# A state-space mixer and sparse FFN layer: another order of the engines in the scan and at its seam, and a weight scaled in place

### Which function is being tuned?

```python
h = _layernorm(x) * (1 + ca) + sa
zxbcdt = h @ in_proj_w.T                      # z 1024, xBC 1280, dt 16
dt = softplus(dt + dt_bias)
xBC = silu(conv4(xBC))                        # x 1024, B 128, C 128
dA_cs = cumsum(dt * -exp(A_log))              # within a chunk
Y_diag = einsum(C, B, tril(exp(seg)), x * dt)
Y_off = einsum(C, carried_state, exp(dA_cs))
y = (Y_diag + Y_off + x * D_skip) * silu(z)
y = y * rsqrt(mean(y * y) + EPS) * norm_w
x = x + ga * (y @ out_proj_w.T)
# then x = x + gb * ffn(_layernorm(x) * (1 + cb) + sb)
```

### What was edited?

In the last block the softplus comes right after the first convolution, the sums after product 5 and the table turns after products 8, 9, 10 and 12, on two pairs of banks. DVE writes the high and low part of each sum into the tables before they are turned, so that ACT only copies them. `out_proj_w` is loaded whole, scaled in place ahead of the last block, rounded by ACT in four pieces and its low part made by DVE in place at the end. In the scan, the skip product goes from GpSimd to ACT (8 scaled copies, `dx` in two buffers), GpSimd fades and weighs before it inverts the deviation, and the sum of squares is three adds instead of one reduce.

```diff
+        table_bank = [[ps[:, 6, :], ps[:, 7, :]], turn_bank]
...
-                pool.wait_ge(sem("dt_turned"), NB + 1)
+                pool.wait_ge(sem("mod_product"), 6)
...
-                for t in range(3):
-                    pool.dma_start(wo_raw[:, t, :], w_out[t]).then_inc(sem("wo_first"), 16)
-                for t in range(0, CT, 2):
-                    pool.wait_ge(sem("wo_high"), t + 1)
-                    pool.tensor_tensor(mx.wo_l[:, t, :], wo_s[:, 0, :], mx.wo_h[:, t, :], ALU.subtract)\
-                        .then_inc(sem("wo_split_even"), 1)
+                pool.dma_start(wo_f[:, :, :], w_out.rearrange("t p d -> p t d")).then_inc(sem("wo_loaded"), 16)
...
-                    for lo in (0, 32):
-                        dve.tensor_copy(by_row[:, :, lo:lo + NCH], sums.rearrange("p c h -> p h c"))
-                        dve.tensor_tensor(by_col[:, :, lo + NH:lo + 2 * NH], log_dt, sums, ALU.subtract)
+                    dve.tensor_tensor(d, ln, turn_bank[0][:, 0:NC], ALU.subtract).then_inc(sem("sums_high"), 1)
+                    dve.wait_ge(sem("sums_high"), 1)
+                    dve.tensor_tensor(by_row[:, :, 32:32 + NCH], sums.rearrange("p c h -> p h c"),
+                                      by_row_r[:, :, 0:NCH].bitcast(F32), ALU.subtract).then_inc(sem("rows_placed"), 1)
...
+                def scale_weights():
...
+                    for t in range(CT):
+                        ins = dve.scalar_tensor_tensor(out=wo_f[:, t, :], in0=wo_f[:, t, :], scalar=nw[:, t:t + 1],
+                                                       in1=modrow[:, 2, :], op0=ALU.mult, op1=ALU.mult)
+                    ins.then_inc(sem("wo_scaled"), 1)
...
+                def low_weights(k):
...
+                    dve.wait_ge(sem("wo_high"), k + 1)
+                    dve.tensor_tensor(mx.wo_l[:, 2 * k:2 * k + 2, :], wo_f[:, 2 * k:2 * k + 2, :],
+                                      mx.wo_h[:, 2 * k:2 * k + 2, :], ALU.subtract)
...
+                        if not has_next and t == 0:
+                            add_dt_bias(b)
+                            softplus_exponent()
+                            softplus_ratio()
+                            softplus_end()
+                        if not has_next and t == 2:
+                            place_sums()
...
+                scale_weights()
                 block_body(NB - 1, False, None)
-                weights_out()
+                for k in range(CT // 2):
+                    low_weights(k)
...
+                    lag = 3 if has_next else 5
                     for j in range(NJ):
                         evacuate(b, j)
-                        if 3 <= j < 3 + NXBC:
-                            activate(b, j - 3)
+                        if not has_next and j == 2:
+                            softplus_logs()
+                        if lag <= j < lag + NXBC:
+                            activate(b, j - lag)
...
+                            decays()
+                        if not has_next and j in (9, 10, 11, 13):
+                            keep_table((9, 10, 11, 13).index(j))
+                        if not has_next and j in (12, 14, 15, 16):
+                            round_out((12, 14, 15, 16).index(j))
...
-                        if not has_next and j == 14:
+                        if not has_next and j == 5:
...
-                        if not has_next and j >= 15:
-                            turn_table(j - 15)
+                        if not has_next and j in (8, 9, 10, 12):
+                            turn_table((8, 9, 10, 12).index(j))
...
                     if prev:
                         invert_rms(c - 1)
-                    if prev:
-                        invert(c - 1, 1 - r)
                     if nxt:
                         fade(c + 1)
                         weigh_left(c + 1, 1 - r)
+                    if prev:
+                        invert(c - 1, 1 - r)
...
-                    if nxt:
-                        pool.wait_ge(sem("gated"), c + 1)
-                        skip_part(c + 1, 1 - r)
...
-                    dve.tensor_reduce(ysum[:, :], ysq[:, :, :].rearrange("p t l -> p l t"), AX.X, ALU.add)\
+                    for level, n in enumerate((CT // 2, CT // 4)):
+                        dve.tensor_tensor(ysq[:, 0:n, :], ysq[:, 0:n, :], ysq[:, n:2 * n, :], ALU.add)\
+                           .then_inc(sem("squares_step"), 1)
+                        dve.wait_ge(sem("squares_step"), c * 2 + level + 1)
+                    dve.tensor_tensor(ysum[:, :], ysq[:, 0, :], ysq[:, 1, :], ALU.add)\
                        .then_inc(sem("squares_summed"), 1)
...
+                def skip_part(c, r):
+
+                    act.wait_ge(sem(f"xbc_loaded{r}"), turn(c, r) * 16 + 16)
+                    if not (isinstance(c, int) and c <= 1):
+                        act.wait_ge(sem("gated"), c - 1)
+                    for t in range(CT):
+                        last = act.activation(dx[:, r, t, :], xz[:, r, t, :], ACT.Copy, scale=mx.dskip[:, t:t + 1])
+                    last.then_inc(sem("dx_made"), 1)
...
                     if nxt:
+                        skip_part(c + 1, 1 - r)
                         keep_x(c + 1, 1 - r)
                         keep_b(c + 1)
```

More of the change, by code:

```diff
@@ L87, in __init__ @@
     def __init__(self, nc, sb):
+        self.wo_l = sb("wo_l", [P, CT, D], F32R)
+        self.wo_l_at = nc.sbuf_top
         self.wo_h = sb("wo_h", [P, CT, D], F32R)
         self.wo_h_at = nc.sbuf_top
-        self.wo_l = sb("wo_l", [P, CT, D], F32R)
-        self.wo_l_at = nc.sbuf_top
         self.seg_rows = sb("seg_rows", [P, NH, P], F32R)
@@ L123, in build @@
         after = sb("after", [P, P])
-        keep_low = sb("keep_low", [P, 2])
         ones = sb("ones", [P, P])
@@ L149, in build @@
             project_stage(nc, sem, sb, ps, x, w_in, w_out, conv_w, conv_b, dt_bias, a_log, d_skip, norm_w, c, w_mod,
-                          xz_dram, ident, upto, after, keep_low, ones, neghalf, eps, modrow, modcol, dt, mx,
+                          xz_dram, ident, upto, after, ones, neghalf, eps, modrow, modcol, dt, mx,
                           over, g_at)
@@ L215, in project_stage @@
 def project_stage(nc, sem, sb0, ps, x, w_in, w_out, conv_w, conv_b, dt_bias, a_log, d_skip, norm_w, c, w_mod,
-                  xz_dram, ident, upto, after, keep_low, ones, neghalf, eps, modrow, modcol, dt, mx, over, steps_at):
+                  xz_dram, ident, upto, after, ones, neghalf, eps, modrow, modcol, dt, mx, over, steps_at):
     with ExitStack() as st:
@@ L224, in project_stage @@
         raw = over("win_raw", [P, 2, KT, WP], tables_at)
-        dtT = over("dtT", [P, TB], tables_at + 2 * KT * WP * 4)
+        dtT = over("dtT", [P, TB], mx.decays_at)
         hT_h = over("hT_h", [P, 2, KT, TB], steps_at, F32R)
         hT_l = over("hT_l", [P, 2, KT, TB], steps_at + 2 * KT * TB * 4, F32R)
[L229 to L232, removed]
+        wm = over("wm", [P, 2, KT, D], mx.wo_l_at)
+        wo_f = over("wo_f", [P, CT, D], mx.wo_l_at)
+        xblk = over("xblk", [P, TT, D], mx.wo_h_at)
+        xn = over("xn", [P, 2, D], mx.wo_h_at + TT * D * 4)
+        hT = over("hT", [P, 2, D], mx.wo_h_at + (TT + 2) * D * 4)
         xraw = sb("xraw", [P, NXBC, TAPS - 1 + TB])
@@ L240, in project_stage @@
         csilu = sb("csilu", [P, KT])
-        cwide = over("cwide", [P, KT, P], mx.decays_at)
+        cwide = over("cwide", [P, KT, P], tables_at + 2 * KT * WP * 4)
         nw = sb("nw", [P, CT])
@@ L249, in project_stage @@
         dA = over("dA", [P, NC], steps_at + 2 * KT * TB * 4)[:, :]
-        wo_raw = over("wo_raw", [P, 3, D], steps_at + 2 * KT * TB * 4 + NC * 4)
-        wo_s = conv
         by_row = over("by_row", [P, NH, P], mx.seg_rows_at)
         by_col = over("by_col", [P, NCH, P], mx.seg_cols_at)
+        by_row_r = over("by_row_r", [P, NH, P], mx.seg_rows_at, F32R)
+        by_col_r = over("by_col_r", [P, NCH, P], mx.seg_cols_at, F32R)
         idle = sb("idle", [P, 1])
@@ L320, in _ @@
                                    pattern=[[-1, P]], channel_multiplier=1).then_inc(sem("const_made"), 1)
[L321 to L328, removed]
                 pool.affine_select(out=upto[:, :], in_=ones[:, :], compare_op=ALU.is_ge, fill=0.0, base=0,
@@ L374, in _ @@
                                    pattern=[[0, 16], [-2, 64]], channel_multiplier=1).then_inc(sem("tables_blank"), 1)
-                pool.wait_ge(sem("product_ready"), (NB - 1) * NJ + 1)
-                for t in range(3):
-                    pool.dma_start(wo_raw[:, t, :], w_out[t]).then_inc(sem("wo_first"), 16)
-                for t in range(0, CT, 2):
-                    pool.wait_ge(sem("wo_high"), t + 1)
-                    pool.tensor_tensor(mx.wo_l[:, t, :], wo_s[:, 0, :], mx.wo_h[:, t, :], ALU.subtract)\
-                        .then_inc(sem("wo_split_even"), 1)
+                pool.dma_start(wo_f[:, :, :], w_out.rearrange("t p d -> p t d")).then_inc(sem("wo_loaded"), 16)
```

(109 more changed lines are left out.)

### What did one profiled run look like?

One profiled execution on the slowest core, in us unless ns is written; L12 is line 12 of the kernel. 1 busy time (PEld: TensorE's weight loads), 2 busy tenths in 40 slices (PEclk: granted clock), 3 DMA queues, 4 the chain that ended last, 5 costly groups with the idle time before them and its releaser, 6 DMA issues. The chain is left out here.

```text
span 1150.5 us, 14799 instructions
## 1 busy us (share of the span) xinstructions
PE 1048.1 (91%) x4886; PEld 822.8 (72%) x4886; DVE 797.8 (69%) x1114; ACT 403.8 (35%) x681; POOL 200.0 (17%) x207
## 2 busy tenths in 40 slices
PE   5999999997688888888876899999999999999998
PEld 2767888875465666565655788888888888888886
DVE  4764948396488888889854566847576775847576
ACT  3442525245344443534333332313232232323221
POOL 1100000211346464645430000000000000000000
PEclk8999999999799999999987999999999999999999
DMA  5761333234334343334275020303135230302001
GB/s 186 228 205 43 106 96 109 64 101 128 123 101 133 100 132 107 131 117 132 91 229 210 19 74 0 109 0 109 35 110 184 70 112 0 109 0 91 0 1 74
DMA packets 74927, 114.25 MB, mean 99 GB/s; under 512 B 5201, under 2 KB 46161, under 8 KB 74897
## 3 DMA queue, kind: packets, MB, share of 16 engines
q1 hardware_dynamic: 65632, 87.66, 23.7%
q0 software_dynamic: 8544, 24.91, 6.8%
q10 hardware_dynamic: 720, 1.31, 0.4%
HBM read 78.20 MB, written 35.65 MB: 99 GB/s over the span
## 5 line engine op out<-in xcount | busy, mean ns | idle before, releaser
L79 PE MATMUL ps<-gT_h,gu_h 128*128 128x512 f32 x512 | 201.1, 393 | 10.3 <-DVE gu_l L1481 6.8
L80 PE MATMUL ps<-gT_l,gu_h 128*128 128x512 f32 x512 | 200.6, 392 | 0.0
L81 PE MATMUL ps<-gT_h,gu_l 128*128 128x512 f32 x512 | 200.4, 391 | 0.0
L1549 DVE TENSOR_TENSOR hid<-sg,ps 128x512 f32<-128x512 f32 x64 | 43.8, 686 | 144.1 <-PE ps L81 95.8
L79 PE MATMUL ps<-hT_h,win_h 128*128 128x512 f32 (+1 forms) x304 | 125.1, 411 | 7.0 <-ACT xraw L621 4.1
L80 PE MATMUL ps<-hT_l,win_h 128*128 128x512 f32 (+1 forms) x304 | 122.3, 402 | 0.0
L81 PE MATMUL ps<-hT_h,win_l 128*128 128x512 f32 (+1 forms) x304 | 121.1, 398 | 0.0
L79 PEld LDWEIGHTS ps<-gT_h,gu_h 128*128 128x128 f32 x512 | 97.0, 189 | 31.4 <-issue 7.1
L81 PEld LDWEIGHTS ps<-gT_h,gu_l 128*128 128x128 f32 x512 | 97.0, 189 | 20.3
L80 PEld LDWEIGHTS ps<-gT_l,gu_h 128*128 128x128 f32 x512 | 97.1, 190 | 20.1
L79 PE MATMUL ps<-dn_h,hs_h 128*128 128x512 f32 x256 | 100.0, 391 | 2.0 <-DVE hs_l L1531 2.0
(11 more groups left out here) (191 smaller groups left out, 1872.9 us busy)
## 6 DMA issues: line engine op xcount, KB each, us to landing
xz_scratch<-stage SPq DMA_DIRECT2D x72, 256.0 KB, 2.3
ffn_raw<-w_gu SPq DMA_DIRECT2D x32, 512.0 KB, 3.4
xz<-xz_scratch SPq DMA_DIRECT2D x16, 640.0 KB, 3.9
xz<-xz_scratch SPq DMA_DIRECT2D x16, 512.0 KB, 3.6
ffn_raw<-w_down SPq DMA_DIRECT2D x16, 512.0 KB, 4.3
win_raw<-w_in SPq DMA_DIRECT2D x8, 580.0 KB, 4.9
xblk<-x POOLq DMA_DIRECT2D x4, 1024.0 KB, 7.7
wm<-w_mod POOLq DMA_DIRECT2D x4, 1024.0 KB, 6.2
```

The lines of the kernel that those rows point to most:

```text
L79: pe.matmul(out, lh, rh, start=(start and i == 0), stop=False)
L80: pe.matmul(out, lh, rl, start=False, stop=False)
L81: last = pe.matmul(out, ll, rh, start=False, stop=(stop and i == n - 1))
L1549: dve.tensor_tensor(hid[:, j, :], sg[:, j % 2, :], up_bank[j % 2], ALU.mult)\
```

### How fast was the old version?

| what | value |
|---|---|
| median of 3 | 1152.82 us |
| the profiled execution's own time; its span | 1152.52 us; 1150.5 us |
| PE, DVE, ACT, GpSimd busy | 1048.1 (91%), 797.8 (69%), 403.8 (35%), 200.0 us (17%) |
| idle before states product (L1305), by GpSimd's `xdl` (L998) | 28.4 us |
| decay mask L1054, DVE | 64 x 963 ns |
| granted TensorE clock, mean | 0.966 of full speed |

### What was predicted before the run?

The prediction saw PE idle at the seam and, in an 18.5 us scan chunk, DVE busy 15.9 and PE 16.6 us. It summed 10 us (seam) + 21 us (scan) = 31 us, from 1152.8 to 1122 us, range 1108 to 1138.

### What happened to the run time?

Run time went down by 5.0%.

The changed kernel takes 1096.11 us (median of its runs) against 1152.78 us: the ratio is 0.9504, with a 95% interval of 0.9485 to 0.9523. The median is over four runs, of which one was disturbed (2668.67 us); the ratio leaves it out, and the other three are 1094.71, 1095.37 and 1096.85 us, so that their own median is 0.7 us lower. The profiled execution took 1094.71 us, its span is 1093.1 us.

What follows compares the result with a forecast made beforehand.

Steps and rivals of the forecast that it cites:

- the scan term: In the scan: 3 us of DVE time saved a chunk, counted as 1.4 us for each of 15 chunks, 21 us.
- The delay: In each scan chunk: GpSimd inverts later, so centred rows come about 1 us later and PE's turn, exponentials and state wait.
- The removal of the skip product: In the scan: GpSimd's 2.88 us product moved to ACT gives back 1.4 us on DVE's first mask pair.
- The gating multiply: In the scan: DVE's last gating multiply, 1.82 us beside GpSimd's fade, comes near 0.7, saving 1.1 us a chunk.
- The adds: In the scan: the sum of squares, 1.97 us, becomes adds over 512, 256 and 128 elements, near 1.4, saving 0.5.
- ScalarE's load: In the scan: ACT gains about 3 us of work, in an idle stretch before its copy of x.
- The seam term: Between last projections and scan: PE idles 10.8 us; starting the tables six products earlier gives about 10 us back.
- The new, early softplus: In the last projection block: ACT has the softplus early, which may hold the PE for 1 or 2 us.
- the sum: Whole kernel: 10 us at the seam plus 21 us in the scan, 31 us, from 1152.8 to 1122 us.

### Why the forecast had the direction right and half of the size

The forecast was 31 us (10 at the seam, 21 in the scan); 56.7 us came. By the run with the new scan behind the old seam (1112.57 us), the scan gave 40.3 us and the seam 16.5 us.

**The main cause**, the largest single part of the gain, is GpSimd's order in the scan. Before, GpSimd waited about 3.2 us in each chunk for the mean and variance of the output before, inverted the deviation from them, and only then faded the state and weighed x, whose inputs were there already. PE's product for the new states waited 2.0 us a chunk for the weighed x (21.8 us in 11 waits), and fade and weighing ran beside VectorE's gating multiply and the low part of y (`y_l`). With the old order alone put back into the changed kernel it took 1115.0 us, 18.9 us more, all of it idle time of PE; with the skip product on GpSimd as well, the old order costs 27.5 us (1131.01 against 1103.55).

**The step that failed** is the scan term, 1.4 us for each of 15 chunks, 21 us. The forecast found 3 us of VectorE's time a chunk and halved it, because GpSimd would weigh x before it inverts, "so the centred rows come about 1 us later and PE's turn of them, the exponentials and the state wait for that". The measured chunk became 2.6 us shorter in the mean (275.00 against 235.60 us for 15 chunks), 2.0 us of it waits and 0.6 us busy time of PE. The delay did not come. In one chunk of the changed kernel's trace the weighing ended at 438.35 us of the span, in GpSimd's former idle stretch; the mean and variance came at 437.83, and the four small steps of the inversion ended 0.78 us after the product with the carried state had started, against 0.71 us before. PE waited for the centred rows once from 320 to 540 us, for 1.5 us. The forecast also counted only what VectorE saved and put the 2.0 us a chunk that PE waited for GpSimd's weighed x at nothing, though they stood in the profile of before (28.4 us in all), and it left out `y_l`, which went from 1676 to 1216 ns once the weighing no longer ran beside it.

**The removal of the skip product, right in its mechanism.** The forecast had GpSimd's skip product slow VectorE's first pair of mask multiplies by 1.4 us. Of their 2.66 us 1.37 came off. But the worth of this part depends on the order: with the skip product alone put back the kernel took 1103.55 us (7.4 us more) and its mask multiplies stayed at 687 ns; with the old order as well it took 1131.01 us (34.9 us more) and they took 1028 ns. An unused GpSimd product at the same place, waited for by nobody, cost 6.0 us. So most of its price is VectorE held up while GpSimd works, and not a wait for the product itself.

The Trainium skill, "SBUF — State Buffer", section "Who interferes with whom", says that a VectorE instruction with two SBUF inputs contends with a GpSimd instruction that reads SBUF, that the port pair the two share is an exclusive lock, and that the order of issue decides which of them blocks. The traces agree: `y_l`, otherwise 1.22 us, started 0.69 us before the end of GpSimd's unused product and ended 1.08 us after it, while VectorE instructions with one PSUM operand kept their 0.68 and 1.21 us beside GpSimd's fade and weighing. The weighing, which started while the gating multiply was still held up, took 2.34 us instead of 1.89.

**The gating multiply**, forecast to lose 1.1 us because the fade beside it comes earlier, went from 1.82 to 0.69 us. **The adds** in place of the reduce, forecast to save 0.5 us: 1.98 us became 1.48 (1.15 and 0.29, with the step between); with the reduce back the kernel took 1102.32 us, 6.2 us more. **ScalarE's load**, forecast to grow by 3 us in an idle stretch: the eight copies take 2.48 us, and ScalarE is still idle for 1.2 us before its copy of x.

**The seam term was mis-sized: 10 us against 16.5.** The forecast took the 10.8 us that PE idled in two windows between 264 and 290 us and took about 1 us off. What came back is 10.8 us of idle time, close to the forecast in part by luck, since they are not the same microseconds. PE idled for 15.2 us from the last block to the first scan product: 5.5 us in the making of the tables, 6.9 us in the step to the scan, and 2.8 us in mid-block at 253 us, where it waited for ScalarE, which had the old, spread softplus ahead of its evacuation. The first and the last went; of the step to the scan 4.4 us stayed. The new, early softplus, expected to hold PE for 1 to 2 us, held it for nothing that the trace shows: the only PE wait between 216 and 276.8 us is that one of 4.4 us. Beyond the idle time, 4.5 us of PE's busy time went, which makes 15.3 us by the traces; the 1.2 us to the 16.5 of the run are near the noise.

**What the sum left out altogether** is the granted clock. In the last block and seam it rose from 0.93 to 0.99, in the scan from 0.95 to 0.99, and PE's busy time for the same matmuls fell by 4.5 and 9.1 us. Of the 56.7 us, 13.7 are that, by the difference of busy time; no run holds the clock still to show it alone. It hangs on the parts together: with GpSimd's old order alone put back PE's busy time in the scan stayed at 225.2 us, with the skip product back on GpSimd too it rose to 232.0 us at a clock of 0.96.

What stays open: the three parts of the scan, put back one at a time, cost 18.9, 7.4 and 6.2 us, together 32.5 of the scan's 40.3 us. Order and skip product together cost 34.9, 8.6 us more than the two alone; with the reduce's 6.2 us that makes 41.1. The kernel with both put back has of the scan's changes only the three adds and the second buffer of the skip product (`dx`); it took 1131.0 us, and the kernel before, less 16.5 us for the seam, would take 1136.3. So the adds are worth about 5.3 us there, close to the 6.2 by themselves, and little is left for anything else in the scan. How much of the 18.9 us is GpSimd's late start and how much VectorE's slowed multiply was not separated: in one chunk of the trace with the old order the weighed x came only 0.63 us behind `yoff`, the carried state's share of y, which VectorE scales and PE needs too. The second `dx` buffer was never taken back alone, and the changes at the seam (the early softplus, the early tables on four banks, the plain copies, the weight scaled in place) were not taken apart.

### What carries over to other kernels?

In an in-order engine's list, put what is ready ahead of what still waits, and look for idle time in front of the small step, not the size of the big one: here a four-step inversion held back two GpSimd products, one of which PE waited for, at a cost of 18.9 us. When VectorE has slow twins of one instruction (2.66 and 1.27 us for the same pair), read what GpSimd does beside each, and count what the engine that sets the pace waits for GpSimd next to VectorE's saved time. When PE's idle time goes, add to the sum what the granted clock gives back on the matmuls that remain.

### What did the runs show of the hardware?

Beside a GpSimd instruction with SBUF inputs that started first, a VectorE instruction with two SBUF inputs waits almost until that one ends (0.69 us became 1.82, 1.22 became 2.15), and one with a PSUM input does not (0.68 and 1.21 us in the same trace). GpSimd pays too, where VectorE's instruction is still running when it starts: the weighing took 2.34 us behind the gating multiply and 1.89 us where VectorE had no instruction with two SBUF inputs; the skip product took 2.88 us behind `y_l` and 1.90 us where it came ahead of it. A reduce of 8 x 128 elements took 1.98 us, adds that halve it 0.69, 0.43 and 0.29 us. The eight scaled copies of 128x128 on ScalarE took 2.48 us for the same data. In the scan the granted clock was 0.95 with 40.7 us of idle time on PE and 0.99 with 10.5, and PE's busy time for the same matmuls was 234.3 and 225.1 us.
